# Another order in the queues of a fused adaLN, attention and mixture-of-experts kernel: warm products moved, splits later, gatings sooner

## The chip, the cores and the metric

The kernel runs on all 8 NeuronCores of one Trainium2 chip, in one launch. Each core takes one of the 8 batch entries (1024 tokens of 128 channels) and never talks to another; the weights are the same for all. The time is the device time of the slowest core, in microseconds. One profiled execution stands beside the timed runs; its profile is that of its slowest core, core 4.

Engines are named as the profile names them: PE is TensorE's matmul, PEld its weight load, DVE is VectorE, ACT ScalarE, POOL GpSimd, SP SyncE.

## The reference, cut to what matters

```python
mod = (silu(c) @ wmod)                       # six rows of 128: sa, ca, ga, sb, cb, gb
ga, gb = sign(ga) * max(|ga|, 0.25), sign(gb) * max(|gb|, 0.25)
h = layernorm(x) * (1 + ca) + sa             # "1"
q, k, v = h @ Wq, h @ Wk, h @ Wv             # 16 heads of 8
beta = sigmoid(h @ Wbeta + b_beta)
# per head: state = state * beta_t + k_t * sum(v_t);  o_t = sum(q_t) * state
z = h + o @ Wo + b_o
x = x + ga * (ln_g * layernorm(z) + ln_b)    # "z"
h = layernorm(x) * (1 + cb) + sb             # "2"
logits = (layernorm(h) * gamma + beta) @ gate_w.T    # "3"
comb = softmax(logits), the two largest of 8 kept
y = sum over e of comb[e] * (gelu(h @ w1[e].T) @ w2[e].T)
out = x + gb * y
```

All eight experts are computed for every token; `comb` is zero for six of them. Everything is float32 at the borders. The first product of the experts is done in three passes of split operands (high times high, high times low, low times high), but for experts 0 to 3 of the first group, which use whole float32.

## The kernel before, in words

A core's 1024 tokens are 8 tiles of 128, in three groups: A has 2 tiles, B 4, C 2. Each group runs through the same stages, and the groups follow each other as in a pipeline: normalization 1 (`stats`, `moments`, `add_epsilon`, `rstd`, `normalize`), `turn_n1` (transposes on PE), `modulate_h` (ACT), the projections `project_beta`, `project_v`, `project_k`, `project_q` (PE), `beta_root`, `vsum`, `beta` (ACT), `key_value`, `scan`, `read_state` (DVE), the sum z in PSUM (`z_from_h`, then `z_from_o`), its normalization (`center_z`, `residual_a`), normalization 2, `turn_n2`, three forms of h2 (`modulate_h2`, `round_h2`, `square_h2`), the router (`route`, then small steps on DVE), and for each of the eight experts `up` (two halves), `gelu`, `down`, `add_expert`.

Nothing plans at run time or at build time. Every engine has a queue written out by hand: a list of calls such as `up(A, 0, 0)` at the end of its block, and the engine carries them out strictly in that order. A step waits on semaphores for what it reads and for banks that it overwrites; whatever stands behind a waiting step waits too. The change is in these lists alone.

What the steps around the change do:

- `keep_warm(n)` on PE (line 1057) issues n products of 128 by 128 in bf16 on a constant into the PSUM bank of the first down. Their result is used by no one. The list of before has 89 of them, 34 at the start.
- `modulation_a` on PE (L1064) makes two of the six modulation rows, products of one column each; it needs `silu` from DVE (L828), which needs the small inputs' DMA. `modulation_b` (L1071) makes the other four.
- `split_w1(e)` on POOL (L350) makes the low half of expert e's up weights, after `round_w1` on ACT (L430) has made the high halves of two experts. The experts are split in the order 4, 5, 6, 7, 0, 1, 2, 3, since group A uses experts 0 to 3 whole. `up` waits for its expert's split.
- `gate_w2(e)` on POOL (L357) multiplies expert e's down weights with the gate row gb. `down(A, e)` waits for it.
- `rstd` on POOL (L344) is the power -1/2 of a variance; `normalize` and `residual_a` wait for it. `add_shift` (L371) makes x plus a shift row, for `residual_a`.
- `mean_part` on DVE (L635) prepares the bias for a `normalize` on ACT. The first normalization of A and the second of A are done on DVE (L627), the others on ACT (L444).

Banks: the projections of B and C use two banks in turn. beta and k share `ps1`, v and q share `ps0`, so

```python
def project_k(g):
    ...
    if g.k:
        pe.wait_ge(beta_tanh_done, nth(g))
def project_beta(g):
    ...
    if g.k > 1:
        pe.wait_ge(x2_done, g.k)
```

k of a group waits until `beta_root` has read beta, q until `vsum` has read v, and beta of C until `residual_a(B)` has read z of B from the same bank. The up products use three banks, the downs two.

Of the kernel before, what the change touches and what calls it, by code (L numbers as in the profile page):

```python
# [44 lines left out]
def adaln_moe_kernel(nc, x, small, wmod, attn, w1T, w2T, out):  # L45
# [7 lines left out]
    A, B, C = GROUPS  # L53

    with ExitStack() as ctx:
# [273 lines left out]
        def _(pool):  # L329
# [50 lines left out]
            split_w1(5)  # L380
            split_w1(6)
            rstd("2", A)
            rstd("1", C)
            add_shift(B)
            add_shift(C)
            split_w1(7)
            split_w1(0)
            gate_w2(0)
            gate_w2(1)
            gate_w2(2)  # L390
            gate_w2(3)
            rstd("z", B)
            rstd("3", A)
# [3 lines left out]
            rstd("2", B)  # L397
            rstd("z", C)
            gate_w2(4)
            gate_w2(5)  # L400
            rstd("3", B)
            rstd("2", C)
            gate_w2(6)
            gate_w2(7)
# [4 lines left out]
        def _(act):  # L409
# [99 lines left out]

            modulate_h(A)  # L510
            repeat_beta()
            repeat_heads(0)
            bias_h(A)
            repeat_heads(1)
# [7 lines left out]
            round_w1(1)  # L522
            bias_h(B)
            beta_root(B)
            round_w1(2)
            vsum(B)
            beta(B)
            round_w1(3)
            modulate_h2(A)
            square_h2(A)  # L530
            normalize("1", C)
            gelu(A, 0, 0)
            gelu(A, 0, 1)
            round_h2(A)
            gelu(A, 1, 0)
            gelu(A, 1, 1)
            gelu(A, 2, 0)
            modulate_h(C)
            bias_h(C)
            vsum(C)  # L540
            gelu(A, 2, 1)
            gelu(A, 3, 0)
            gelu(A, 3, 1)
            gelu(A, 4, 0)
            gelu(A, 4, 1)
            exp_root(A)
            beta_root(C)
            gelu(A, 5, 0)
            beta(C)
            gelu(A, 5, 1)  # L550
            normalize("2", B)
# [3 lines left out]
            square_h2(B)  # L555
            round_h2(B)
            modulate_h2(B)
            gelu(A, 7, 1)
            gelu(B, 0, 0)
            gelu(B, 0, 1)  # L560
            gelu(B, 1, 0)
            gelu(B, 1, 1)
            gelu(B, 2, 0)
            gelu(B, 2, 1)
            gelu(B, 3, 0)
            exp_root(B)
            normalize("2", C)
            gelu(B, 3, 1)
            gelu(B, 4, 0)
            modulate_h2(C)  # L570
            round_h2(C)
# [3 lines left out]
            square_h2(C)  # L575
            gelu(B, 6, 0)
            gelu(B, 6, 1)
# [3 lines left out]
            exp_root(C)  # L581
# [18 lines left out]
        def _(dve):  # L600
# [270 lines left out]
            def set_warm():  # L871
                nc.vector.memset(warm[:], 1.0).then_inc(warm_set, 1)  # L872
# [19 lines left out]
            set_warm()  # L892
            half_beta_bias()
            stats("1", A)
            fold_gamma()
            moments("1", A)
            silu_gate()
            silu()
            add_epsilon("1", A)
            modulation_a()  # L900
            normalize("1", A)
# [5 lines left out]
            add_epsilon("1", B)  # L907
            modulation_b()
            scan(A)
            sign_gates()  # L910
            read_state(A)
            size_gates()
            mean_part("1", B)
# [6 lines left out]
            center_z(A)  # L920
            center_gate()
            residual_a(A)
            moments("1", C)
            stats("2", A)
            add_epsilon("1", C)
            moments("2", A)
            add_epsilon("2", A)
            normalize("2", A)
            key_value(B)
            mean_part("1", C)  # L930
            scan(B)
            read_state(B)
            low_h2(A)
            stats("z", B)
            router_mean(A)
            moments("z", B)
            router_mean_square(A)
            add_epsilon("z", B)
            router_variance(A)
            center_z(B)  # L940
            router_epsilon(A)
            residual_a(B)
            scale_logits(A)
            stats("2", B)
            bias_logits(A)
            moments("2", B)
            sort_logits(A)
            add_epsilon("2", B)
# [6 lines left out]
            mean_part("2", B)  # L955
            exp_base(A)
            exp_square(A, 0)
            key_value(C)
            exp_square(A, 1)
            sum_exps(A)  # L960
            choose_exps(A)
            invert_sum(A)
            combine(A)
            scan(C)
            add_expert(A, 0)
            read_state(C)
            add_expert(A, 1)
            add_expert(A, 2)
            add_expert(A, 3)
            low_h2(B)  # L970
            stats("z", C)
            router_mean(B)
            moments("z", C)
            router_mean_square(B)
            router_variance(B)
            center_z(C)
            router_epsilon(B)
            add_epsilon("z", C)
            residual_a(C)
            stats("2", C)  # L980
            moments("2", C)
            add_epsilon("2", C)
            add_expert(A, 4)
            scale_logits(B)
            bias_logits(B)
            add_expert(A, 5)
            sort_logits(B)
            mean_part("2", C)
            below_top(B)
            index_top(B)  # L990
            add_expert(A, 6)
            exp_denominator(B)
            mark_top(B)
            exp_reciprocal(B)
            choose(B)
            exp_base(B)
            exp_square(B, 0)
            exp_square(B, 1)
# [352 lines left out]
```

## Time and profile before

| | |
|---|---|
| time, median of 3 runs | 88.72 us (88.1 to 88.94) |
| time of the profiled execution | 89.08 us |
| its span, core 4 (cores: 84.5 to 86.8) | 86.8 us |
| PE busy | 82.2 us, 609 instructions |
| DVE busy | 54.5 us, 260 instructions |
| ACT busy | 42.3 us, 98 instructions |
| POOL busy | 25.3 us, 41 instructions |
| DMA | 3.93 MB, nearly all in the first 15 us |

The span goes from a core's first to its last instruction; the time of the execution has 2.28 us besides. A float32 product shows as two instructions in the profile. A busy share is no statement on how fast PE works: the rows of its products must be read for their durations, and the cores must be compared with each other.

### The profile page before, as it was taken

The page shows a single profiled execution, that of the slowest core. Times are in us where ns is not written, and L with a number is a line of the kernel's source. Part 1 is how long each engine was busy: PE and PEld are TensorE (multiplying, and loading weights), DVE is VectorE, ACT ScalarE, POOL GpSimd, SP SyncE. Part 2 cuts the span into 40 slices and gives each one's busy share as a digit, 9 for nine tenths or more (in the row PEclk, how much of TensorE's full clock was granted, in tenths as well). Part 3 has the DMA queues.
Part 4 walks back from the last instruction along what each step waited for, and adds up shares of the span by engine and source line. Part 5 has one row for each costly group of instructions (what it writes and reads, how often), then busy time and mean ns, then how long its engine had stood idle before and what let it go on. Part 6 is the DMA issues. An engine that isn't in the chain of part 4 may idle for free.

```text
span 86.8 us, 1845 instructions; the slowest of 8 cores (84.5 to 86.8 us)
## 1 busy us (share of the span) xinstructions
PE 82.2 (95%) x609; PEld 74.5 (86%) x609; DVE 54.5 (63%) x260; ACT 42.3 (49%) x98; POOL 25.3 (29%) x41
## 2 busy tenths in 40 slices
PE   5979999999999999999999999999999999999970
PEld 5969898844969999899898899998998999999960
DVE  0044548796989898967569865663168785350370
ACT  4301554998963489990763920029405405619200
POOL 4030021698999974000597000000020000000000
PEclk9999999999999999999999999999999999999999
DMA  0989995000000000000000001000000002000001
GB/s 14 155 191 272 325 367 200 0 4 0 0 0 0 0 8 4 0 0 0 0 0 4 8 0 60 0 0 0 8 0 0 0 0 85 36 0 0 8 4 60
DMA packets 1737, 3.93 MB, mean 45 GB/s; under 512 B 320, under 2 KB 960, under 8 KB 1472
## 3 DMA queue, kind: packets, MB, share of 16 engines
q1 hardware_dynamic: 1584, 3.81, 15.0%
q8 instruction: 5, 0.08, 0.4%
q14 instruction: 4, 0.03, 0.2%
q10 hardware_dynamic: 144, 0.01, 0.1%
HBM read 3.29 MB, written 0.52 MB: 44 GB/s over the span
## 4 chain that ended last, share of the span: by engine, by line
PE 75%; DVE 6%; POOL 6%; issue 5%; DMA 4%; ACT 1%; DVEq 0%; POOLq 0%
PE down_ps L1198 33%; PE up_ps L1184 8%; PE up_ps L1185 8%; PE up_ps L1187 8%; DMA small_sb<-in_small 4%; PE down_ps L1057 3%; POOL w_lo L350 2%; PE ps L1051 2%; PE up_ps L1180 2%; DVE state_cm L652 2%; PE ps L1166 2%; POOL r L344 2%; PE ps L1144 2%; PE ps L1165 2%; PE ps L1047 1%
## 5 line engine op out<-in xcount | busy, mean ns | idle before, releaser
L1198 PE MATMUL down_ps<-w_gated,hidden_cm 128*128 128x128 f32 x256 | 30.8, 276 | 0.0
L507 ACT ACTIVATE hidden_cm<-up_ps 128x256 f32<-128x256 f32 (+1 forms) x48 | 20.9, 454 | 20.1 <-PE up_ps L1187 15.9
L1198 PEld LDWEIGHTS down_ps<-w_gated,hidden_cm 128*128 128x128 f32 x256 | 30.0, 192 | 0.4
L811 DVE SCALAR_TENSOR_TENSOR x_tm<-down_ps,comb_tm,x_tm 128x128 f32<-128x128 f32 x64 | 18.7, 344 | 16.1 <-PE down_ps L1198 16.1
L344 POOL TENSOR_TENSOR r<-ve,minus_half 128x2 f32<-128x2 f32 (+1 forms) x9 | 7.2, 804 | 28.3 <-DVE ve L709 17.3
L1184 PE MATMUL up_ps<-h_hi,w_hi 128*128 128x256 f32 (+1 forms) x40 | 14.5, 364 | 0.0
L1185 PE MATMUL up_ps<-h_hi,w_lo 128*128 128x256 f32 (+1 forms) x40 | 13.1, 327 | 0.0
L1187 PE MATMUL up_ps<-h_lo,w_hi 128*128 128x256 f32 (+1 forms) x40 | 13.1, 326 | 0.0
L1057 PE MATMUL down_ps<-warm 128*128 128x128 bf16 x89 | 9.1, 280 | 1.1 <-DVE warm L872 1.1
L1057 PEld LDWEIGHTS down_ps<-warm 128*128 128x128 bf16 x89 | 8.4, 134 | 1.2 <-DVE warm L872 1.1
L1187 PEld LDWEIGHTS up_ps<-h_lo,w_hi 128*128 128x128 f32 x40 | 7.5, 188 | 0.7
L1185 PEld LDWEIGHTS up_ps<-h_hi,w_lo 128*128 128x128 f32 x40 | 7.6, 190 | 0.6
L1184 PEld LDWEIGHTS up_ps<-h_hi,w_hi 128*128 128x128 f32 x40 | 7.6, 189 | 0.6
L350 POOL TENSOR_TENSOR w_lo<-w,w_hi 128x256 fp32r<-128x256 f32 x8 | 6.5, 842 | 0.0
L444 ACT ACTIVATE n_tm<-x_tm,nmr,r 128x128 f32<-128x128 f32 x12 | 5.0, 485 | 2.0 <-DVE nmr L635 2.0
L357 POOL TENSOR_TENSOR w_gated<-w,rows 128x256 f32<-128x256 f32 x8 | 5.8, 753 | 0.0
L480 ACT ACTIVATE h_cm<-ps,mods,scales 128x256 f32<-128x256 f32 (+1 forms) x3 | 1.9, 634 | 8.0 <-PE ps L1047 8.0
L344 POOL TENSOR_TENSOR r_z<-ve_z,minus_half 128x2 f32<-128x2 f32 (+1 forms) x3 | 2.4, 805 | 10.9 <-DVE ve_z L619 10.9
L1051 PE MATMUL ps<-h_cm,made_w 128*128 128x512 f32 (+1 forms) x12 | 4.9, 503 | 0.0
L607 DVE BATCH_NORM_STATS2 bn<-x_tm 128x6 f32<-128x128 f32 x16 | 3.6, 279 | 1.5 <-DMA x_tm<-in_x 1.5
L1180 PE MATMUL up_ps<-h_cm,w 128*128 128x256 f32 x16 | 4.0, 385 | 0.0
L1180 PEld LDWEIGHTS up_ps<-h_cm,w 128*128 128x128 f32 x16 | 2.8, 191 | 0.3
(127 smaller groups left out, 103.0 us busy)
## 6 DMA issues: line engine op xcount, KB each, us to landing
w<-in_w1T SPq DMA_DIRECT2D x1, 1024.0 KB, 9.5
w<-in_w2T SPq DMA_DIRECT2D x1, 1024.0 KB, 11.5
attn_in<-in_attn SPq DMA_DIRECT2D x1, 264.0 KB, 4.5
x_tm<-in_x SPq DMA_DIRECT2D x2, 128.0 KB, 6.3
x_tm<-in_x SPq DMA_DIRECT2D x1, 256.0 KB, 6.8
wmod_sb<-in_wmod SPq DMA_DIRECT2D x1, 256.0 KB, 6.9
out<-x_tm SPq DMA_DIRECT2D x2, 128.0 KB, 1.7
out<-x_tm SPq DMA_DIRECT2D x1, 256.0 KB, 2.1
```

The costliest lines, as they stand in the source:

```text
L344: nc.gpsimd.tensor_tensor(ln_r[ln][:, g.at_tiles], ln_ve[ln][:, g.at_tiles], minus_half[:, 0:g.tiles], ALU.pow).then_inc(r_done[ln], 1)
L350: nc.gpsimd.tensor_tensor(w1_lo[:, of_e], w1[:, of_e], w1_hi[:, of_e].bitcast(F32), ALU.subtract)\
L357: nc.gpsimd.tensor_tensor(w2_gated[:, e], w2[:, e], rows[:, GATE_B:GATE_B + 1, :].broadcast_to([P, 2, P]), ALU.mult)\
L507: nc.scalar.activation(hidden_of(g, e)[:, f], src, ACT.Gelu).then_inc(gelu_done, 1)
L811: ins = nc.vector.scalar_tensor_tensor(out=x2_tm[:, at], in0=down_ps[:, j % DOWN_BANKS, tile(t)], scalar=comb_tm[:, g.first_tile + t, e:e ...
L1051: return nc.tensor.matmul(dst[:, 0:g.n], weights, h_cm[:, g.tok], start=True, stop=True)
L1057: nc.tensor.matmul(down_ps[:, 0, 0:P], warm[:], warm[:], start=True, stop=True)
L1180: nc.tensor.matmul(dst, w1[:, w], h2_cm[:, g.tok], start=True, stop=True).then_inc(up_done, 1)
L1184: nc.tensor.matmul(dst, w1_hi[:, w], h2_hi[:, g.tok], start=True, stop=False)
L1185: nc.tensor.matmul(dst, w1_lo[:, w], h2_hi[:, g.tok], start=False, stop=False)
L1187: nc.tensor.matmul(dst, w1_hi[:, w], h2_lo[:, g.tok], start=False, stop=True).then_inc(up_done, 1)
L1198: ins = nc.tensor.matmul(down_ps[:, j % DOWN_BANKS, tile(t)], hidden_of(g, e)[:, f, tile(t)], w2_gated[:, e, f, :], start=f == 0, stop=f == 1)
```

## The change

The functions are untouched. The order of calls is another on POOL, ACT, DVE and PE, and `keep_warm` stands in ten places instead of seven, with 96 products instead of 89. A few lines of the diff for PE and POOL:

```diff
-            keep_warm(34)
+            keep_warm(44)
             modulation_a()
-            keep_warm(15)
+            keep_warm(8)
             turn_n1(A)
-            keep_warm(9)
-            project_k(A)
+            keep_warm(12)
             project_beta(A)
             project_v(A)
+            project_k(A)
             project_q(A)
...
             split_w1(4)
-            split_w1(5)
-            split_w1(6)
+            rstd("1", C)
+            gate_w2(0)
             rstd("2", A)
```

The opening of PE. Rows with `down_ps<-warm` are the warm products, L1064 is modulation_a, L1047 the turn of n1, L1051 the projections (`attn_in` holds k's weights, `made_w` those of the others), L1138 and L1144 the two parts of z, L1081 modulation_rows. Before:

```order
L1057 MATMUL down_ps<-warm 128x128 x34
L1064 MATMUL ps<-silu_c,wmod_sb 128x1 x2
L1057 MATMUL down_ps<-warm 128x128 x15
L1047 MATMUL up_ps<-ident,n_tm 128x128 x2
L1057 MATMUL down_ps<-warm 128x128 x9
L1051 MATMUL down_ps<-h_cm,attn_in 128x256
L1051 MATMUL up_ps<-h_cm,made_w 128x256 x3
L1071 MATMUL ps<-silu_c,wmod_sb 128x1 x4
L1138 MATMUL up_ps<-ident,hb_cm 128x128 x2
L1057 MATMUL down_ps<-warm 128x128 x15
L1144 MATMUL up_ps<-attn_in,o_cm 128x128 x2
```

The same stretch of the changed kernel:

```order
L1057 MATMUL down_ps<-warm 128x128 x44
L1064 MATMUL ps<-silu_c,wmod_sb 128x1 x2
L1057 MATMUL down_ps<-warm 128x128 x8
L1047 MATMUL up_ps<-ident,n_tm 128x128 x2
L1057 MATMUL down_ps<-warm 128x128 x12
L1051 MATMUL up_ps<-h_cm,made_w 128x256 x2
L1051 MATMUL down_ps<-h_cm,attn_in 128x256
L1051 MATMUL up_ps<-h_cm,made_w 128x256
L1071 MATMUL ps<-silu_c,wmod_sb 128x1 x4
L1138 MATMUL up_ps<-ident,hb_cm 128x128 x2
L1057 MATMUL down_ps<-warm 128x128 x8
L1144 MATMUL up_ps<-attn_in,o_cm 128x128 x2
```

Ten products more ahead of the modulation, seven fewer behind it, three more before the projections, k in third place, and seven fewer ahead of z_from_o(A). Further on, project_k(B) moves behind project_q(B), route(A) ahead of z_from_o(B), and two of the four ups that stood there behind it.

POOL from the shift of A on (L371 is add_shift, L350 split_w1, L344 rstd, L357 gate_w2), as a piece of the difference:

```order
 L371 TENSOR_TENSOR xb_tm<-x_tm,rows 128x256
-L350 TENSOR_TENSOR w_lo<-w,w_hi 128x256 x3
-L344 TENSOR_TENSOR r<-ve,minus_half 128x2 x2
-L371 TENSOR_TENSOR xb_tm<-x_tm,rows 128x512
-L371 TENSOR_TENSOR xb_tm<-x_tm,rows 128x256
-L350 TENSOR_TENSOR w_lo<-w,w_hi 128x256 x2
-L357 TENSOR_TENSOR w_gated<-w,rows 128x256 x4
-L344 TENSOR_TENSOR r_z<-ve_z,minus_half 128x4
+L350 TENSOR_TENSOR w_lo<-w,w_hi 128x256
+L344 TENSOR_TENSOR r<-ve,minus_half 128x2
+L357 TENSOR_TENSOR w_gated<-w,rows 128x256
+L344 TENSOR_TENSOR r<-ve,minus_half 128x2
```

Behind those follow gates 1 to 7, rstd("3", A), splits 5 to 7, and only then rstd("z", B); add_shift(B) comes behind that, and the splits of experts 0 to 3 behind rstd("z", C).

PE from the last ups of A on, where C is projected (L1184, L1185 and L1187 are the three passes of an up, L1198 is down). Now:

```order
L1051 MATMUL ps<-h_cm,made_w 128x256 x2
L1184 MATMUL up_ps<-h_hi,w_hi 128x256
L1185 MATMUL up_ps<-h_hi,w_lo 128x256
L1187 MATMUL up_ps<-h_lo,w_hi 128x256
L1051 MATMUL ps<-h_cm,attn_in 128x256
L1198 MATMUL down_ps<-w_gated,hidden_cm 128x128 x8
L1138 MATMUL ps<-ident,hb_cm 128x128 x2
L1198 MATMUL down_ps<-w_gated,hidden_cm 128x128 x4
L1144 MATMUL ps<-attn_in,o_cm 128x128 x2
L1047 MATMUL ps<-ident,n_tm 128x128 x4
```

The first row is project_q(C) and project_beta(C), and one up stands between them and project_k(C). Before, project_beta(C) stood three ups ahead of project_k(C), and project_q(C) after both.

On DVE, A's scan moves ahead of modulation_b, mean_part("1", C) ahead of normalize("2", A) and so out from between key_value(B) and scan(B), and small steps of the router change places with additions of experts. On ACT, round_w1 of all pairs moves ahead of vsum(B), and the gelus are interleaved with other steps of B and C in another way.

## Rows read from the trace of the kernel before

**Rows 1.** Page: busy us (share of span) of engines; granted TensorE clock in 40 slices.

```profile
PE 82.2 (95%) x609; PEld 74.5 (86%) x609; DVE 54.5 (63%) x260; ACT 42.3 (49%) x98; POOL 25.3 (29%) x41
PEclk9999999999999999999999999999999999999999
```

**Rows 2.** Chain of work that ended last, core 4: start us, us, what.

```profile
24.95 1.16 PE ps L1144 x8
...
27.66 0.89 PE down_ps L1198 x8
...
84.14 0.35 DVE x_tm L811
```

**Rows 3.** Spans of the cores and mean granted clock.

```profile
core 1: 85.2 us, clock 1.000
...
core 4: 86.8 us, clock 1.000
```

**Rows 4.** Timeline of PE, core 1, opening: start us, us, line, operation, tiles, count.

```profile
4.68 0.99 PE L1064 MATMUL ps<-silu_c,wmod_sb 128*128 128x1 f32 x4
5.53 1.63 PE L1057 MATMUL down_ps<-warm 128*128 128x128 bf16 x15
6.99 0.39 PE L1047 MATMUL up_ps<-ident,n_tm 128*128 128x128 f32 x2
...
8.13 0.67 PE L1051 MATMUL down_ps<-h_cm,attn_in 128*128 128x256 f32 x2 [0.24 <-ACT h_cm L452]
```

**Rows 5.** Timeline of PE, core 5, opening.

```profile
5.58 1.76 PE L1057 MATMUL down_ps<-warm 128*128 128x128 bf16 x15
...
8.52 1.19 PE L1051 MATMUL down_ps<-h_cm,attn_in 128*128 128x256 f32 x2
```

**Rows 6.** Timeline of PE, core 0, opening.

```profile
5.25 1.00 PE L1057 MATMUL down_ps<-warm 128*128 128x128 bf16 x15
```

**Rows 7.** Timeline of PE, core 4, opening.

```profile
5.34 0.98 PE L1064 MATMUL ps<-silu_c,wmod_sb 128*128 128x1 f32 x4 [0.47 <-DVE silu_c L828]
```

**Rows 8.** Timeline of DVE, core 1, 10 to 24 us.

```profile
10.92 0.16 DVE L844 TENSOR_SCALAR scales<-ps 128x1 f32<-128x1 f32 x1 [0.23 <-PE ps L1071]
...
11.06 0.68 DVE L652 TENSOR_TENSOR_SCAN state_cm<-beta_cm,kv_cm 128x256 f32<-128x256 f32 x1
...
11.92 0.42 DVE L658 TENSOR_TENSOR o_cm<-up_ps,state_cm 128x256 f32<-128x256 f32 x1
...
19.38 0.68 DVE L643 TENSOR_TENSOR kv_cm<-ps,vsum_cm 128x512 f32<-128x512 f32 x1
19.98 0.78 DVE L635 SCALAR_TENSOR_TENSOR nmr<-mv,r 128x2 f32<-128x2 f32 x1
20.68 1.82 DVE L652 TENSOR_TENSOR_SCAN state_cm<-beta_cm,state_cm,kv_cm 128x512 f32<-128x512 f32 x1
```

**Rows 9.** Timeline of PE, core 1, 12 to 24 us.

```profile
12.40 0.71 PE L1144 MATMUL up_ps<-attn_in,o_cm 128*128 128x128 f32 x4
...
15.90 1.94 PE L1051 MATMUL ps<-h_cm,made_w 128*128 128x512 f32 x4
...
21.17 1.89 PE L1180 MATMUL up_ps<-h_cm,w 128*128 128x256 f32 x8
23.28 1.16 PE L1144 MATMUL ps<-attn_in,o_cm 128*128 128x128 f32 x8 [0.22 <-DVE o_cm L658]
```

**Rows 10.** Timeline of POOL, core 1, 19 to 24 us.

```profile
19.46 1.96 POOL L371 TENSOR_TENSOR xb_tm<-x_tm,rows 128x512 f32<-128x512 f32 x2
21.38 2.33 POOL L350 TENSOR_TENSOR w_lo<-w,w_hi 128x256 fp32r<-128x256 f32 x2
```

**Rows 11.** Groups by form, core 4: count | busy us, mean ns of one | idle before.

```profile
L350 POOL TENSOR_TENSOR w_lo<-w,w_hi 128x256 fp32r<-128x256 f32 x8 | 6.5, 842 | 0.0
L357 POOL TENSOR_TENSOR w_gated<-w,rows 128x256 f32<-128x256 f32 x8 | 5.8, 753 | 0.0
L468 ACT ACTIVATE beta_tanh<-ps,half_b_beta 128x256 f32<-128x256 f32 x1 | 0.5, 458 | 0.0
```

More of the change, by code:

```diff
@@ L391, in _ @@
             gate_w2(3)
-            rstd("z", B)
-            rstd("3", A)
+            gate_w2(4)
+            gate_w2(5)
+            gate_w2(6)
+            gate_w2(7)
+            rstd("3", A)
+            split_w1(5)
+            split_w1(6)
+            split_w1(7)
+            rstd("z", B)
+            add_shift(B)
+            rstd("2", B)
+            add_shift(C)
+            rstd("z", C)
+            split_w1(0)
             split_w1(1)
@@ L396, in _ @@
             split_w1(3)
[L397 to L400, printed above, removed]
+            rstd("2", C)
             rstd("3", B)
-            rstd("2", C)
-            gate_w2(6)
-            gate_w2(7)
             rstd("3", C)
@@ L522, in _ @@
             round_w1(1)
-            bias_h(B)
[L524 to L528, printed above, removed]
+            round_w1(2)
+            round_w1(3)
+            vsum(B)
+            beta_root(B)
+            normalize("1", C)
+            beta(B)
+            bias_h(B)
+            square_h2(A)
             modulate_h2(A)
-            square_h2(A)
-            normalize("1", C)
+            round_h2(A)
             gelu(A, 0, 0)
             gelu(A, 0, 1)
-            round_h2(A)
             gelu(A, 1, 0)
@@ L537, in _ @@
             gelu(A, 2, 0)
+            gelu(A, 2, 1)
+            exp_root(A)
+            gelu(A, 3, 0)
             modulate_h(C)
+            gelu(A, 3, 1)
             bias_h(C)
[L540 to L543, printed above, removed]
             gelu(A, 4, 0)
             gelu(A, 4, 1)
-            exp_root(A)
-            beta_root(C)
+            vsum(C)
             gelu(A, 5, 0)
-            beta(C)
             gelu(A, 5, 1)
-            normalize("2", B)
             gelu(A, 6, 0)
@@ L907, in _ @@
             add_epsilon("1", B)
+            scan(A)
             modulation_b()
-            scan(A)
+            read_state(A)
             sign_gates()
-            read_state(A)
+            mean_part("1", B)
             size_gates()
-            mean_part("1", B)
             floor_gates()
@@ L1229, in _ @@
             up(A, 0, 1)
+            route(A)
+            z_from_o(B)
+            down(A, 0)
             up(A, 1, 0)
             up(A, 1, 1)
-            z_from_o(B)
-            route(A)
             up(A, 2, 0)
+            up(A, 2, 1)
+            down(A, 1)
+            up(A, 3, 0)
             turn_n1(C)
-            down(A, 0)
-            project_v(C)
-            down(A, 1)
-            up(A, 2, 1)
-            up(A, 3, 0)
             up(A, 3, 1)
@@ L1243, in _ @@
             up(A, 4, 1)
-            project_beta(C)
+            project_v(C)
             up(A, 5, 0)
@@ L1247, in _ @@
             up(A, 6, 0)
-            project_k(C)
             up(A, 6, 1)
             up(A, 7, 0)
-            z_from_h(C)
             project_q(C)
-            turn_n2(B)
+            project_beta(C)
             up(A, 7, 1)
+            project_k(C)
             down(A, 2)
             down(A, 3)
+            z_from_h(C)
+            down(A, 4)
             z_from_o(C)
-            route(B)
+            turn_n2(B)
+            down(A, 5)
+            down(A, 6)
+            down(A, 7)
             up(B, 0, 0)
             up(B, 0, 1)
+            route(B)
+            down(B, 0)
             up(B, 1, 0)
             up(B, 1, 1)
+            turn_n2(C)
             up(B, 2, 0)
-            down(A, 4)
-            down(A, 5)
             up(B, 2, 1)
             up(B, 3, 0)
-            down(A, 6)
             up(B, 3, 1)
             up(B, 4, 0)
-            down(A, 7)
-            down(B, 0)
+            up(B, 4, 1)
+            up(B, 5, 0)
+            route(C)
             down(B, 1)
+            up(B, 5, 1)
+            up(B, 6, 0)
             down(B, 2)
             down(B, 3)
-            turn_n2(C)
-            up(B, 4, 1)
-            up(B, 5, 0)
-            up(B, 5, 1)
-            up(B, 6, 0)
             down(B, 4)
-            route(C)
             down(B, 5)
@@ L1304, in _ @@
             up(C, 5, 1)
+            down(C, 4)
+            down(C, 5)
             up(C, 6, 0)
```

144 lines of the change are left out of this document (71 added, 73 removed).

## Prediction

> **What bounds the kernel now.** First I read the page: PE is busy 95% of the span, DVE 63% [rows 1]. So PE decides unless it waits. In the chain of the slowest core, 4, the sum of B's attention output (z_from_o(B)) starts at 24.95 and the last addition at 84.14 [rows 2]: 61.85 us of the span of 86.8 lie behind that start, nearly all of it products that the result needs. The change adds and removes none of these. What can move is the front: let T be the start of z_from_o(B).
>
> Then the cores. Core 1 ends after 85.2 us, core 4 after 86.8 [rows 3]. Core 1 has T at 23.28 [rows 9], and 85.2 - 23.28 = 61.9, the same rest: the whole difference between cores lies ahead of T. The timelines of PE show it. Fifteen warm products take 1.00 us in core 0, 1.63 in core 1, 1.76 in core 5 [rows 4 to 6]. Off a tail of about 0.16 that is 0.056 us a product in core 0 (128 columns at 2.4 GHz) and 0.107 in core 5 (1.2 GHz), although the clock column of the page is full throughout [rows 1]. Core 0 had risen to the upper level before these products, core 1 at their end (near 7.0), core 5 not even by project_k(A): its pair takes 1.19 us from 8.52, core 1's 0.67 from 8.13 [rows 4, 5]. Call the start of that first projection P: 8.13 in core 1, 8.5 to 9.2 in cores that are still at the lower level, where four projections cost more as well. The time is that of the slowest core, here 4, and it is one of these.
>
> What PE did before it rose or didn't: 34 dense products, then the modulation's products of one column, from 4.68 to 5.53 in core 1 and up to 5.58 in core 5, in which almost no column flows; core 4 besides waited for the silu until 5.34 [rows 4, 5, 7].
>
> **The opening.** Ten more products in front cost 10 x 0.107 = 1.07 us where the level is low: the modulation starts at 5.75 and not at 4.68. Core 4's wait for the silu is covered. Behind it stand 8 products for 15, so in a core that rises at 7.0, as core 1 did, the turn of n1(A) starts at 5.75 + 0.85 + 4 x 0.107 + 4 x 0.056 = 7.25 instead of 6.99 [rows 4]; P follows 1.14 later, 8.4. A core that rose by 5.2 loses nothing, as it waits for n1 there. One that rises only at 7.9 turns at 7.46, 0.2 slower, and has P near 8.8. I choose that the longer dense stretch makes every core rise before its projections, since five of eight did so with the shorter one. The slowest of eight then has P = 8.5, 0.37 above core 1's. This is the largest choice in the forecast.
>
> **Group A and the shift of B.** PE now projects beta, v, k, q and not k, beta, v, q: beta_root, vsum and with them kv(A) come one projection (0.45) earlier. On DVE modulation_b stood ahead of A's scan and waited for PE until 10.92 [rows 8]; now the scan fills that wait, and A's state is read at 11.07 on core 1's scale, not at 11.92. PE has 7 warm products less (0.39) ahead of z_from_o(A), and a wait for DVE behind them is gone too: 11.72 instead of 12.40 [rows 9]. mean_part("1", B) gains 0.85 less 0.19 for two small steps now ahead of it, and normalize, rows, turn and modulate of B follow: the projections of B start at 15.90 - 0.66 = 15.24 [rows 9].
>
> **Group B to T.** Two projections of B take 1.94 [rows 9], four 3.88; with three warm products (0.17) and the signal (0.13) K(B) is there at 19.42. kv(B) used to start at 19.38, held by n2(A) [rows 8]: of the 0.66 nothing is left here, since K is now the last of the four. What is won is the step between kv and scan: mean_part("1", C), 0.78 there, has moved ahead. The scan starts at 20.1 and not at 20.68, T is at 22.74 and not at 23.28: -0.54. PE gets there at the same time: z_from_h(B) from 20.1 (0.97), two ups (0.43 each: four took 1.89 with a tail of 0.19, rows 9), route(A) (0.8, two such ups' worth) make 22.74. POOL's part is no bound: split, rstd("1", C), gate_w2(0), rstd("2", A) end near 18.1, n2(A) follows at 18.7, ahead of K.
>
> One more thing counts here. B's scan took 1.82 us for 512 columns, A's 0.68 for 256 [rows 8]: 0.5 more than twice A's, and POOL's additions into xb ran at just that time, 19.46 to 21.4 [rows 10]. I keep 1.82 for the new scan, since the gate_w2 steps (0.75 each, rows 11) run there one behind the other; the bounds are 1.3 and 2.0. The Trainium skill ("SBUF — State Buffer", section "Who interferes with whom") says that an instruction of VectorE with two inputs in SBUF and one of GpSimd that reads SBUF shut each other out: the second waits for the whole of the other. By that the scan would start up to 0.75 late and then last 1.3. The trace's 1.82 agrees, and T would hardly change, as PE itself is busy up to 22.74.
>
> **Behind T.** PE has now done route(A) and not two ups ahead of T: +0.07. Then the cover of POOL's moved steps, on core 1's scale. From T PE does z_from_o(B) 1.0, down 0.9 [rows 2], four ups 1.74, down 0.9, two ups and a turn 1.1, two split ups 0.7, project_v(C) 0.55: up(A, 5, 0) wants split 5 at 29.6. POOL: gates 1 to 7 5.3 and the scan's time 1.2 behind 18.1, rstd("3", A) 0.7, splits 5 to 7 at 0.84 [rows 11]: ready from 26.1 on. rstd("z", B) 1.0 and add_shift(B) 1.3 end near 30.1, residual_a(B) at 31.2; project_beta(C), behind it, is reached 2.3 later than up(A, 5, 0), at 31.9. n2(B) is there near 36.4 (rstd("2", B) and 1.6 of normalize), wanted at 37.3. split_w1(0) waits for rstd("z", C) and ends near 40.1, wanted by up(B, 0, 0) at 40.6. So these moves cost nothing, but only 0.5 to 3 us of cover hold them. On PE one place is bare: project_k(C) needs the bank that beta_root(C) reads, and between project_beta(C) and it stands one up only, three products of 256 columns, 0.36. Root 0.46 [rows 11] and signals 0.25 are 0.71, so PE waits 0.35. Downs stand in more and smaller groups; bounds for all behind T are -0.4 (products alone would fill about 57.8 of the 59 us, so joints hold 1.3) and +0.8. I take 0.07 + 0.35 = +0.42. Warm products outside the opening fall from 55 to 52, and each fills a wait or stands in the 0.66.
>
> **The sum.** 8.5 + (22.74 - 8.13) = 23.11 for T, + 61.85 + 0.42 = a span of 85.4. The profiled execution took 89.08 us with a span of 86.8, 2.28 outside: 85.4 + 2.28 = 87.7, 1.4 below it. The median of the three runs is 88.72, the lowest 88.1; against the median the forecast is 1.2% less. About 1% is what a measurement of this kernel can tell from no change, so 87.83 is the bound to faster and the forecast lies just inside.
>
> **Rivals.**
> A. One core in eight still rises only behind the projections of A. For it: the sparse stretch is as long as before, only later, and cores 1 and 5 did the same products at nearly the same times, yet only one rose. Then P is 9.3, four projections cost 0.46 more, T = 9.3 + 14.61 + 0.46 = 24.4, span 86.7, time 89.0, or 88.4 as a median where half of the runs are so: no change. Chance 0.22. The Trainium skill ("TensorE: Matmul & The Clock Gate", Part 1) says that the number of products that run at the lower rate differs from run to run of one kernel; by that this would strike some executions and spare others.
> B. Nothing behind T is bare, the joints save 0.4, every core rises in time: span 84.6, time 86.9, faster by 2%. Against it: K(C)'s 0.35 comes straight from the queue. Chance 0.13.
> C. Slower: POOL's queue becomes the bound. rstd("z", B) now stands behind seven gates, rstd("3", A) and three splits, and all of B and C behind it, down to split_w1(0), on which the first up of B waits with 0.5 of cover. If DVE shuts POOL out for 0.3 more in each of some 12 steps, it is 3.6 late, less 0.5 to 1.5 of cover: PE waits 2.1 to 3.1, time 89.8 to 90.8. It decides from 1.5 of lateness on. For it: two splits beside the scan took 2.33 [rows 10], against 0.84 for a mean one [rows 11]. Against it: fewer DVE steps with two inputs in SBUF stand there now. Chance 0.15.
> My forecast has 0.50, with times from 87.2 to 88.2.
>
> Faster by over 1%: 0.35 of the forecast's 0.50, and B: 0.48. Within 1%: its other 0.15 and A: 0.37. Slower: C, 0.15. The range takes in the forecast, B, A and a little of what lies between A and C: 86.8 to 89.2.
>
> **What would show it.** Right: no core's first projection pair above 0.75 us; spans of the cores within 0.8 us; T near 23.1 in the slowest; A's scan right behind its kv; some 0.35 of waiting before project_k(C). Wrong: a pair of 1.19 in any core (A); PE waiting before up(B, 0, 0) or project_beta(C) for what POOL ends (C); no wait at project_k(C) (B).

## The result: 0.9% faster, by another split between opening and middle than forecast

| | before | changed |
|---|---|---|
| median, 14 runs each | 88.81 us (88.1 to 89.03) | 87.91 us (87.76 to 89.72) |
| ratio (95% interval) | | 0.9906 (0.9889 to 0.9922) |
| profiled execution | 89.08 us | 87.79 us |
| its span, and the cores' spans | 86.8 us, 84.5 to 86.8 | 85.6 us, 84.6 to 85.6 |

The intervals in this document leave out, on each side, every execution over 1.5% above the quickest of its kernel; the medians count all. The forecast was 87.7 us with a range from 86.8 to 89.2. The time lies in it; as a ratio, 0.9% falls just inside "within 1%", which had 0.37, and not in "faster by over 1%", which had 0.48.

The page of the changed kernel, engines and clock, and its cores:

```profile
PE 80.6 (94%) x616; PEld 73.8 (86%) x616; DVE 55.0 (64%) x260; ACT 42.9 (50%) x98; POOL 26.5 (31%) x41
...
PEclk9999999999999999999999999999999999999998
```

```profile
core 0: 85.6 us, clock 0.996
...
core 4: 85.3 us, clock 1.000
```

PE has 7 instructions more and yet 1.6 us less of busy time [rows 1]: the products run quicker in the opening. Core 4, the slowest before at 86.8 [rows 3], now takes 85.3. The timeline of PE in core 0, now the slowest, shows why. Its first six rows answer to [rows 4, 5]; below them stand z_from_o(A), V, Q and K of B, turn_n2(A), z_from_h(B) and T, as in [rows 9]:

```profile
1.06 4.88 PE L1057 MATMUL down_ps<-warm 128*128 128x128 bf16 x44 [1.06 <-DVE warm L872]
5.72 0.91 PE L1064 MATMUL ps<-silu_c,wmod_sb 128*128 128x1 f32 x4
6.50 0.61 PE L1057 MATMUL down_ps<-warm 128*128 128x128 bf16 x8
6.94 0.39 PE L1047 MATMUL up_ps<-ident,n_tm 128*128 128x128 f32 x2
7.16 0.83 PE L1057 MATMUL down_ps<-warm 128*128 128x128 bf16 x12
8.07 1.10 PE L1051 MATMUL up_ps<-h_cm,made_w 128*128 128x256 f32 x4
...
11.66 0.66 PE L1144 MATMUL up_ps<-attn_in,o_cm 128*128 128x128 f32 x4
...
15.41 1.94 PE L1051 MATMUL ps<-h_cm,made_w 128*128 128x512 f32 x4
17.18 0.33 PE L1057 MATMUL down_ps<-warm 128*128 128x128 bf16 x3
17.42 1.10 PE L1051 MATMUL ps<-h_cm,made_w 128*128 128x512 f32 x2
18.35 1.02 PE L1051 MATMUL ps<-h_cm,attn_in 128*128 128x512 f32 x2
...
19.98 0.44 PE L1047 MATMUL ps<-ident,n_tm 128*128 128x128 f32 x2 [0.55 <-DVE n_tm L627]
...
20.68 1.13 PE L1138 MATMUL ps<-ident,hb_cm 128*128 128x128 f32 x8
...
23.37 1.14 PE L1144 MATMUL ps<-attn_in,o_cm 128*128 128x128 f32 x8
```

The 44 products take 4.88 us, the lower level to their end, but the 8 behind the modulation take 0.61, 0.056 each off a tail of 0.16: the upper level. P, the first projection, is at 8.07, T at 23.37. All eight cores rose before their projections; P lies between 7.28 and 8.09 and is the start of project_beta(A), which now comes first. Before, cores 4, 5 and 7 were still low there and had P at 9.13, 8.52 and 8.64.

Now read it by differences. T - P was 15.15 in core 1 before [rows 4, 9]; it is 15.30. Span less T (below: the rest) was 61.9; it is 62.2. So against a core that had risen, everything that was gained was gained ahead of P, and the new order behind it cost about half a microsecond. In core 4 before, whose first projections ran at the lower level, T - P was 15.82; that loss is gone too, and it belongs to the opening. PE shows one new wait in that stretch, 0.55 for DVE's n_tm. DVE and POOL of the same core show what made it:

```profile
16.93 0.75 DVE L619 TENSOR_SCALAR ve<-mv 128x2 f32<-128x2 f32 x1
...
18.50 1.43 DVE L627 TENSOR_SCALAR n_tm<-x_tm,mv,r 128x128 f32<-128x128 f32 x2 [0.75 <-POOL r L344]
19.85 0.68 DVE L643 TENSOR_TENSOR kv_cm<-ps,vsum_cm 128x512 f32<-128x512 f32 x1
20.62 1.67 DVE L652 TENSOR_TENSOR_SCAN state_cm<-beta_cm,state_cm,kv_cm 128x512 f32<-128x512 f32 x1
```

```profile
16.93 0.73 POOL L357 TENSOR_TENSOR w_gated<-w,rows 128x256 f32<-128x256 f32 x1
17.76 0.70 POOL L344 TENSOR_TENSOR r<-ve,minus_half 128x2 f32<-128x2 f32 x1
18.43 5.94 POOL L357 TENSOR_TENSOR w_gated<-w,rows 128x256 f32<-128x256 f32 x7
```

Before the change, core 1:

```profile
17.03 0.66 DVE L619 TENSOR_SCALAR ve<-mv 128x2 f32<-128x2 f32 x1
...
17.87 0.17 DVE L619 TENSOR_SCALAR ve<-mv 128x2 f32<-128x2 f32 x1
...
18.86 0.60 DVE L627 TENSOR_SCALAR n_tm<-x_tm,mv,r 128x128 f32<-128x128 f32 x2 [0.82 <-POOL r L344]
```

Gate 0 and the variance of 2 columns for rstd("2", A) start together at 16.93, and the little step takes 0.75 us, where it took 0.17. rstd("2", A) then starts 0.6 late. n2(A), 0.60 before, takes 1.43 beside gates 1 to 7. K(B) was done at 19.37; kv(B) waits until 19.85. Something of the kind cost time before as well, though less: the variance step of C, just ahead of A's in DVE's queue, took 0.66 beside a split, and kv(B) started 0.4 behind the end of K(B), held by n2(A).

### The profile page after: what moved, and what is told of

Its sections match the earlier page's. It is cut to its first block, busy times and chain, and to the rows that moved or that the text cites. A ratio compares the mean times of both kernels' runs of the same rounds, so it can differ in the third digit from the quotient of the medians.

```text
span 85.6 us, 1859 instructions; the slowest of 8 cores (84.6 to 85.6 us)
## 1 busy us (share of the span) xinstructions
PE 80.6 (94%) x616; PEld 73.8 (86%) x616; DVE 55.0 (64%) x260; ACT 42.9 (50%) x98; POOL 26.5 (31%) x41
## 4 chain that ended last, share of the span: by engine, by line
PE 81%; POOL 7%; issue 4%; DVE 2%; ACT 2%; DVEq 0%; POOLq 0%
PE down_ps L1198 34%; PE up_ps L1184 8%; PE up_ps L1185 8%; PE up_ps L1187 8%; PE down_ps L1057 7%; PE up_ps L1180 4%; POOL r L344 3%; PE ps L1051 2%; PE ps L1166 2%; PE ps L1138 2%; PE ps L1165 2%; PE ps L1144 2%; PE ps L1047 2%; ACT beta_tanh L468 1%; DVE n_tm L627 1%
## 5 line engine op out<-in xcount | busy, mean ns | idle before, releaser
L1198 PE MATMUL down_ps<-w_gated,hidden_cm 128*128 128x128 f32 x256 | 31.4, 276 | 0.0
L1198 PEld LDWEIGHTS down_ps<-w_gated,hidden_cm 128*128 128x128 f32 x256 | 30.1, 192 | 0.5 <-issue 0.2
L1184 PE MATMUL up_ps<-h_hi,w_hi 128*128 128x256 f32 (+1 forms) x40 | 14.6, 366 | 0.0
L344 POOL TENSOR_TENSOR r<-ve,minus_half 128x2 f32<-128x2 f32 (+1 forms) x9 | 7.7, 856 | 21.7 <-DVE ve L619 11.9
L1185 PE MATMUL up_ps<-h_hi,w_lo 128*128 128x256 f32 (+1 forms) x40 | 13.1, 327 | 0.0
L1187 PE MATMUL up_ps<-h_lo,w_hi 128*128 128x256 f32 (+1 forms) x40 | 13.1, 327 | 0.0
L1187 PEld LDWEIGHTS up_ps<-h_lo,w_hi 128*128 128x128 f32 x40 | 7.5, 188 | 0.7
L1184 PEld LDWEIGHTS up_ps<-h_hi,w_hi 128*128 128x128 f32 x40 | 7.6, 189 | 0.6
L1185 PEld LDWEIGHTS up_ps<-h_hi,w_lo 128*128 128x128 f32 x40 | 7.6, 190 | 0.6
L357 POOL TENSOR_TENSOR w_gated<-w,rows 128x256 f32<-128x256 f32 x8 | 6.7, 866 | 0.0
L350 POOL TENSOR_TENSOR w_lo<-w,w_hi 128x256 fp32r<-128x256 f32 x8 | 6.1, 789 | 0.0
L1051 PE MATMUL ps<-h_cm,made_w 128*128 128x512 f32 (+1 forms) x12 | 4.7, 496 | 0.0
L344 POOL TENSOR_TENSOR r_z<-ve_z,minus_half 128x2 f32<-128x2 f32 (+1 forms) x3 | 2.4, 805 | 6.3 <-DVE ve_z L619 6.2
L627 DVE TENSOR_SCALAR n_tm<-x_tm,mv,r 128x128 f32<-128x128 f32 x4 | 2.0, 550 | 1.7 <-POOL r L344 1.7
L1047 PE MATMUL ps<-ident,n_tm 128*128 128x128 f32 x14 | 2.5, 280 | 0.6 <-DVE n_tm L627 0.6
```

The costliest lines, as they stand in the source:

```text
L344: nc.gpsimd.tensor_tensor(ln_r[ln][:, g.at_tiles], ln_ve[ln][:, g.at_tiles], minus_half[:, 0:g.tiles], ALU.pow).then_inc(r_done[ln], 1)
L350: nc.gpsimd.tensor_tensor(w1_lo[:, of_e], w1[:, of_e], w1_hi[:, of_e].bitcast(F32), ALU.subtract)\
L357: nc.gpsimd.tensor_tensor(w2_gated[:, e], w2[:, e], rows[:, GATE_B:GATE_B + 1, :].broadcast_to([P, 2, P]), ALU.mult)\
L1051: return nc.tensor.matmul(dst[:, 0:g.n], weights, h_cm[:, g.tok], start=True, stop=True)
L1184: nc.tensor.matmul(dst, w1_hi[:, w], h2_hi[:, g.tok], start=True, stop=False)
L1185: nc.tensor.matmul(dst, w1_lo[:, w], h2_hi[:, g.tok], start=False, stop=False)
```

## The experiments: opening, lock and order taken apart

My theory: the opening carries the whole gain, and POOL's gatings, drawn in front of rstd("2", A) and beside n2(A), shut DVE out and took back what the shorter group A had won. The rivals: the new order helps by itself (the opening is incidental); or POOL's queue is late behind T as well.

**The opening alone** (the kernel before with the new opening; k(A) stays first).

```diff
-            keep_warm(34)
+            keep_warm(44)
             modulation_a()
-            keep_warm(15)
+            keep_warm(8)
             turn_n1(A)
-            keep_warm(9)
+            keep_warm(12)
```

> The queues of before with only the opening of the change (44, 8 and 12 warm products for 34, 15 and 9). Theory 'clock': what the change gained is the slow cores' gain, the new orders give nothing on balance. Then the slowest core has P near 8.2, T = P + 15.15 = 23.35, a span of 85.3 and 87.6 us, ratio to before 0.986 to 0.991, and no core has a first projection pair above 0.75 us. Theory 'order': the earlier group A and the shorter way to B's scan carry the gain; then this kernel is between 88.2 and 88.8.

Measured: 87.99 us (87.41 to 88.03) against 88.67, 0.8% less by the medians; ratio 0.9947 (0.9913 to 0.9982). That falls short of the 87.6 of the theory. No core was low, T - P was 15.15 to 15.18 in the slowest ones, the rest 62.0. P reached 8.70 in core 7, later than in the changed kernel. Its PE and DVE tell why:

```profile
6.54 0.85 PE L1057 MATMUL down_ps<-warm 128*128 128x128 bf16 x8
7.51 0.44 PE L1047 MATMUL up_ps<-ident,n_tm 128*128 128x128 f32 x2
```

```profile
6.72 0.16 DVE L839 TENSOR_SCALAR scales<-ps 128x1 f32<-128x1 f32 x1 [2.07 <-PE ps L1064]
6.79 0.15 DVE L840 COPY mods<-ps 128x1 f32<-128x1 f32 x1
6.86 0.59 DVE L627 TENSOR_SCALAR n_tm<-x_tm,mv,r 128x128 f32<-128x128 f32 x2
```

In the old order DVE reads modulation_a's result, which is now later, ahead of normalizing A. In the changed kernel n1 stands first (5.81) and PE turns it at 6.94. That swap on DVE, which the description of the change above does not name, is the one other edit that the opening needs.

**The old opening** (the changed kernel with 34, 15 and 9).

```diff
-            keep_warm(44)
+            keep_warm(34)
             modulation_a()
-            keep_warm(8)
+            keep_warm(15)
             turn_n1(A)
-            keep_warm(12)
+            keep_warm(9)
```

> The changed kernel with the opening of before (34, 15 and 9). Theory 'clock': in most executions one core or more is at the lower level in its first projections again (pair of 1.19 us), and the time is back at 88.6 to 89.0. Theory 'order': 88.0 to 88.3, since the queues behind keep their gain.

Measured: 88.38 (87.73 to 90.29) against 88.67; ratio 0.9982 (0.9942 to 1.0021), no difference that can be told, and between what the two theories said. Seven cores had P from 7.25 to 8.10. Core 1 was low through all 15 products and rose only in its first projections, and its span of 86.3 set the time:

```profile
5.81 1.76 PE L1057 MATMUL down_ps<-warm 128*128 128x128 bf16 x15
...
8.75 1.25 PE L1051 MATMUL up_ps<-h_cm,made_w 128*128 128x256 f32 x4
```

Without the new opening the new order wins nothing that can be measured.

**24 products in front** (the changed kernel).

```diff
-            keep_warm(44)
+            keep_warm(24)
```

> The changed kernel with 24 warm products in front instead of 44 (8 and 12 behind, as it has). Theory 'clock': with a short dense stretch more cores are still at the lower level in their first projections (pair 1.19 us or more), at least one core in nearly every execution; P 8.5 to 9.2 in those, T 24 to 24.5, time 88.6 to 89.3. Rival 'n1': the number in front does not matter as n1 sets the turn; then P falls to 7.3 to 7.9 in all cores and the time to 87.3.

Measured: 88.92 (88.29 to 100.66) against 88.66, 0.3% more by the medians; ratio 1.0062 (1.0017 to 1.0108), in which only 5 of the 29 executions of the kernel before stand. The changed kernel was 1.0% below the kernel before by its medians. Seven of eight cores were low at their projections. Core 3, then core 0, which rose:

```profile
6.94 1.49 PE L1057 MATMUL down_ps<-warm 128*128 128x128 bf16 x12
8.22 2.02 PE L1051 MATMUL up_ps<-h_cm,made_w 128*128 128x256 f32 x4
```

```profile
6.13 0.83 PE L1057 MATMUL down_ps<-warm 128*128 128x128 bf16 x12
7.04 1.10 PE L1051 MATMUL up_ps<-h_cm,made_w 128*128 128x256 f32 x4
```

The same instructions, 0.9 us more for two projections, and T at 24.55 against 22.34. P of the low cores was 7.72 to 8.31, earlier than the 8.5 to 9.2 expected, since fewer products stand ahead of it; T - P was 15.45 to 16.38 in them, and 15.30 in core 0. With 34 in front, three of eight cores were low in the profiled execution of before and one of eight in that of the old opening; with 44, none in any of the ten profiled executions with that opening.

**The opening with n1 moved** (the opening alone, and on DVE `normalize("1", A)` ahead of `modulation_a`).

```diff
-            modulation_a()
             ...
+            modulation_a()
```

> The queues of before with the new opening of PE and, on DVE, normalize 1 of A ahead of modulation_a. Theory: with 44 products in front the modulation ends at 6.3 or later, and n1(A), which stood behind it on DVE, made the turn wait (6.65 to 7.17 in the run with the opening alone). With n1 ahead of it the turn starts right behind the 8 products: P of a core that starts its modulation at 5.72 is 8.0 to 8.2 instead of 8.35 to 8.7, T - P stays at 15.15, time 87.3 to 87.6, so 0.4 below the opening alone and below the whole change. Rival: P is bound elsewhere; 87.9 to 88.0 again.

Measured: 87.48 (87.19 to 87.61); the kernel before beside it 88.66 (87.14 to 89.0), 1.3% less by the medians. The ratio, 0.9969 (0.9926 to 1.0011), shows no difference by itself, but only 5 of the 29 executions of the kernel before stand in it. All 12 of this run were quicker than 27 of those 29. T - P is 15.15 and 15.16 in the slowest cores (7.96 to 23.12 in core 6), the rest 62.0. By the medians these four edits give 1.2 us, at least the 0.9 of the whole change.

**Group A undone** (the changed kernel with k(A) first and the scan of A behind modulation_b again).

```diff
             add_epsilon("1", B)
-            scan(A)
             modulation_b()
+            scan(A)
...
+            project_k(A)
             project_beta(A)
             project_v(A)
-            project_k(A)
             project_q(A)
```

> The changed kernel with group A's two moves undone: k, beta, v, q on PE and modulation_b ahead of the scan on DVE. Theory: they brought the projections of B 0.43 earlier; undone, T - P is 15.3 + 0.4 = 15.7 and the time 88.2 to 88.4. Rival: what binds T is POOL's chain (lock on the variance and n2) at its own times, and less than 0.15 changes.

Measured: 88.53 (88.37 to 89.56) against 88.66; ratio 1.0032 (0.9989 to 1.0075), on the same 5 of 29. T - P is 15.91 in core 0 (7.83 to 23.74) and 15.90 in core 1. The DVE rows of core 0 answer to [rows 8]:

```profile
10.62 0.16 DVE L844 TENSOR_SCALAR scales<-ps 128x1 f32<-128x1 f32 x1 [0.22 <-PE ps L1071]
...
10.77 0.68 DVE L652 TENSOR_TENSOR_SCAN state_cm<-beta_cm,kv_cm 128x256 f32<-128x256 f32 x1
```

So group A's new order is worth 0.6 us, more than the 0.4 expected here and close to the 0.66 of the forecast, and all the rest of the reordering between P and T costs 15.9 - 15.15 = 0.75 us on balance.

**Gate 0 behind rstd("2", A)** (the changed kernel, one swap on POOL).

```diff
-            gate_w2(0)
             rstd("2", A)
+            gate_w2(0)
```

> The changed kernel with one swap on POOL: rstd of 2 A ahead of gate_w2(0). Theory 'lock': the variance step of 2 A waited for gate 0 (0.75 against 0.16 us), so rstd, n2(A) and kv(B) come 0.45 to 0.65 earlier (kv is bound by K(B) then), although the second piece of n2(A) still meets a gate. T - P 14.85 to 15.0. Rival: the step is slow for another reason; T - P stays at 15.3.

Measured: 87.45 (87.16 to 87.7) against 88.79; ratio 0.9858 (0.9835 to 0.9881), 0.5% better than the changed kernel's ratio, with intervals apart. DVE, core 0:

```profile
16.81 0.17 DVE L619 TENSOR_SCALAR ve<-mv 128x2 f32<-128x2 f32 x1
...
17.80 1.43 DVE L627 TENSOR_SCALAR n_tm<-x_tm,mv,r 128x128 f32<-128x128 f32 x2 [0.76 <-POOL r L344]
19.30 0.69 DVE L643 TENSOR_TENSOR kv_cm<-ps,vsum_cm 128x512 f32<-128x512 f32 x1
```

The little step is back at 0.17, n2(A) starts at P + 9.84 and not P + 10.43, T - P is 14.82 (7.96 to 22.78), and the rest stays at 62.2. n2(A) still takes 1.43 beside the gates, but K(B), done at P + 11.30, is now the later one. The place of one instruction of POOL decides 0.5 us.

**All gatings behind n2(A)** (the changed kernel, one wait on POOL).

```diff
             rstd("2", A)
+            pool.wait_ge(n2_done, 1)
             gate_w2(1)
```

> The changed kernel, but POOL waits for the normalization 2 of A before gate_w2(1). Theory 'lock': the second of the two tensor_scalar pieces of n2(A), 0.78 us in the changed kernel against 0.34 alone, waited for POOL's gate; without the gate beside it the two take 0.60, kv(B) starts 0.45 earlier (bound by K(B) then), T is 0.4 to 0.5 earlier, time 0.4 lower than the changed kernel (87.3 to 87.5). Rival 'K': kv(B) is bound by project_k(B) anyway: no more than 0.1 is won. Rival 'gates late': POOL's 0.6 of delay shows in rstd z of B and costs it again.

Measured: 88.08 (87.74 to 89.05) against 88.67, 0.7% less by the medians; ratio 0.9948 (0.9917 to 0.9979). n2(A) takes 0.60 again and T - P is 14.81 in core 0. Only half of the theory holds, though: the rest grew to 85.9 - 23.15 = 62.75. In core 0:

```profile
30.61 1.13 DVE L678 SCALAR_TENSOR_TENSOR x_tm<-ps,r_z,xb_tm 128x128 f32<-128x128 f32 x4 [1.37 <-POOL xb_tm L371]
...
33.67 1.32 DVE L812 SCALAR_TENSOR_TENSOR x_tm<-down_ps,comb_tm,x_tm 128x128 f32<-128x128 f32 x4
```

DVE stands 1.37 us at residual_a(B) for POOL's add_shift(B), and behind it in DVE's queue wait the router's last steps of A and the first addition, which frees a bank that PE wants for its next down. The wait is as long as in the changed kernel (1.38), since POOL holds the steps ahead of it as well; what grew is the distance from T: residual_a(B) starts at T + 7.46 and not T + 6.76, the downs behind K(C) at T + 11.23 and not T + 10.79. T came 0.5 sooner, but POOL did not: add_shift(B) starts at P + 20.85, in the changed kernel at P + 20.64. (In the profiled execution, 88.63 us, core 4 is the slowest for another reason: `attn_in` landed late and P was 8.97.)

**POOL's order rearranged** (the changed kernel: rstd("2", A), the wait for n2(A), gates 0 to 3, add_shift(B), gate 4, rstd("3", A), splits 5 and 6, rstd("z", B), split 7, gates 5 to 7).

```diff
-            gate_w2(0)
             rstd("2", A)
+            pool.wait_ge(n2_done, 1)
+            gate_w2(0)
...
+            add_shift(B)
             gate_w2(4)
-            gate_w2(5)
...
             rstd("z", B)
-            add_shift(B)
+            split_w1(7)
+            gate_w2(5)
```

> The changed kernel with another order on POOL alone: rstd of 2 A ahead of every gate_w2, a wait for n2(A) behind it, add_shift(B) behind gates 0 to 3, gates 5 to 7 behind the splits. Theory 'lock and POOL queue': without a gate beside them, the variance of 2 A (0.75 us in the changed kernel) and the second piece of n2(A) (0.78) take 0.15 and 0.34; kv(B) is then bound by K(B) and starts P + 11.3 instead of P + 11.8, T is near P + 14.8 instead of P + 15.3; residual_a(B) no longer waits 1.38 us for xb(B), so that the first addition of A and with it down(A, 2) come in time, and the rest behind T stays at 62.1. Time 87.3 to 87.5. Rival 'something else takes it': T - P falls but the rest grows by the same amount again, as where POOL waits for n2(A) alone (62.75); then 87.8 to 88.1.

Measured: 87.58 (87.46 to 87.73) against 88.79; ratio 0.9869 (0.9849 to 0.9888). T - P 14.82, rest 62.1 in core 1. The loss behind T is gone. Against the single swap of gate 0 (0.9858) nothing is won, as kv(B) starts at P + 11.34 in both, right behind K(B).

**beta(C) ahead of q(C)**, in the changed kernel, then on top of POOL's order.

```diff
-            project_q(C)
             project_beta(C)
+            project_q(C)
```

> The changed kernel with project_beta(C) ahead of project_q(C). The prediction's own term: PE waits 0.35 for beta_root(C) in front of project_k(C), since one up only covers it; with q as a second cover (0.43) the wait is gone, and the time falls by 0.3 (87.5 to 87.7). Rival: beta(C) itself would then wait for residual_a(B), which ends at 31.2 in the trace of the changed kernel while PE gets there at 32.0, so no wait; or DVE's kv(C), behind additions of A, takes the gain: then no change.

> The same, and project_beta(C) ahead of project_q(C). Theory: beta(C) first alone gained nothing because down(A, 2) then waited for the first addition of A, which waited for residual_a(B) and POOL's xb(B); with that gone the 0.3 us ahead of project_k(C) count in full: the rest behind T is 61.7, the time 87.0 to 87.2. Rival: PE then waits at the next place; as e5.

Alone: 87.87 (87.67 to 91.02) against 88.67; ratio 0.9945 (0.9912 to 0.9978). By the medians that is 0.9% less, as in the changed kernel, so the 0.3 expected did not come. The wait before project_k(C) is gone, yet the downs behind it begin 0.69 behind K(C)'s start (core 2, 33.48 and 34.17), not 0.50 as in the changed kernel, and take 2.02 and not 1.95. By the queues they need the bank that A's first addition frees. The first two additions start at 33.46 and take 1.32 together, so the first ends near 34.12, just ahead of the downs. On top of POOL's order: 87.0 (86.83 to 87.7); ratio 0.9816 (0.9785 to 0.9847), another 0.5% less, T to the end 61.8, 0.3 less than with POOL's order alone. In core 2 residual_a(B) no longer waits for POOL, and the first addition comes sooner relative to T:

```profile
29.02 1.13 DVE L678 SCALAR_TENSOR_TENSOR x_tm<-ps,r_z,xb_tm 128x128 f32<-128x128 f32 x4
...
32.65 1.33 DVE L812 SCALAR_TENSOR_TENSOR x_tm<-down_ps,comb_tm,x_tm 128x128 f32<-128x128 f32 x4
```

The 0.3 us of this edit could be had only once the other wait, right behind it, was shorter too.

**K(B) not last** (on top of the last: PE projects beta, v, k, q of B without the four warm products; on ACT beta_root(B) ahead of vsum(B), and normalize("1", C) behind the forms of h2(A)).

```diff
-            project_v(B)
             project_beta(B)
-            keep_warm(3)
-            project_q(B)
+            project_v(B)
             project_k(B)
-            keep_warm(1)
+            project_q(B)
```

> The same, and group B's front in another order: beta, v, k, q on PE without the four warm products among them, and on ACT beta_root, vsum, beta, bias_h of B ahead of normalize 1 of C. Theory: K(B) is ready 0.9 us earlier (it is third, and its wait for beta_root is covered by v), kv(B) at P + 10.4, and then PE itself is the bound: turn of n2(A), z_from_h(B), two ups, route(A) end near P + 14.2. T is 0.5 to 0.6 earlier than with the POOL order alone: 86.4 to 86.7. Rival: n2(A) is late enough (P + 10.3) or the scan meets the gates of POOL again, and only 0.1 to 0.2 is won.

Measured: 86.69 (86.63 to 87.03) against 88.79; ratio 0.9786 (0.9764 to 0.9809), the best of all, 2.1% under the kernel before and 1.2% under the changed one. In core 3:

```profile
17.75 1.10 PE L1052 MATMUL ps<-h_cm,attn_in 128*128 128x512 f32 x2 [0.17 <-ACT beta_tanh L469]
```

```profile
18.15 0.60 DVE L628 TENSOR_SCALAR n_tm<-x_tm,mv,r 128x128 f32<-128x128 f32 x2 [0.75 <-POOL r L344]
18.89 0.69 DVE L644 TENSOR_TENSOR kv_cm<-ps,vsum_cm 128x512 f32<-128x512 f32 x1
```

K(B), third and not last, ends at 18.85, and kv(B) follows it, 10.57 behind P and not 11.78; n2(A) had ended at 18.75. T - P is 14.29 (8.32 to 22.61).

## Why the prediction was right, and where it was not

**What bounds the kernel, and the opening.** Right in kind. Products and P behaved as said: the longer dense stretch makes every core rise before its projections. The two experiments with the old opening and with 24 in front bear it out from the other side: one core and seven cores were low again. Rival A, one core still low, did not come with 44. The size was off: P of the slowest core 8.5 forecast, 8.07 measured, 0.4 too much. Part of this is the one execution: in the eight other profiled ones with this opening and n1 moved, the highest P of the eight cores was 7.96 to 8.97, 8.33 in the middle, and in the highest three (8.66, 8.74, 8.97) PE waited for h of A. The spans of the cores lay within 1.0 us, where 0.8 was said. Two things were missed. PE had risen by the 8 products in every core (by 6.5 in core 0, not near 7.0 as core 1 before), and n1 no longer stood behind modulation_a on DVE; with that swap undone P was 8.65 and 8.70.

**Group A.** Right: the state of A is read at P + 2.94, as forecast, and z_from_o(A) starts at P + 3.59, as forecast. The next link missed by 0.23: V(B) starts at P + 7.34 and not P + 7.11. rstd("1", B) on POOL takes 0.45 longer than before. It ran beside A's scan before too, but had started 0.29 ahead of it [rows 8]; now the scan starts 0.06 ahead. In core 0:

```profile
10.23 0.69 DVE L652 TENSOR_TENSOR_SCAN state_cm<-beta_cm,kv_cm 128x256 f32<-128x256 f32 x1
```

```profile
10.29 1.46 POOL L344 TENSOR_TENSOR r<-ve,minus_half 128x4 f32<-128x4 f32 x1 [4.51 <-DVE ve L619]
```

Before, core 1:

```profile
10.77 1.01 POOL L344 TENSOR_TENSOR r<-ve,minus_half 128x4 f32<-128x4 f32 x1 [5.29 <-DVE ve L619]
```

With group A undone, core 0 again, it is first again (the scan at 10.77) and back at its length:

```profile
10.48 1.01 POOL L344 TENSOR_TENSOR r<-ve,minus_half 128x4 f32<-128x4 f32 x1 [4.52 <-DVE ve L619]
```

mean_part("1", B), which needs it, ran at P + 3.70 and not at P + 3.54 as the forecast has it: 0.16 of the 0.23. The rest are small delays on ACT behind it.

**Group B to T.** This is the step that failed: "POOL's part is no bound", with n2(A) at 18.7, ahead of K(B). On P's scale I had n2(A) start at P + 10.57 and last 0.60. It started at P + 10.43 and lasted 1.43, so that PE turned it at P + 11.91 and began z_from_h(B) at P + 12.61, where P + 11.97 was forecast; from there to T it took 2.69 and 2.64. T - P became 15.30, not 14.61. The K projection itself was on time, done at P + 11.30 as forecast, though by luck: V(B) started 0.23 late, and the four projections with their three warm products took 3.96, where 4.18 had been counted. I had weighed the lock between VectorE and GpSimd for the scan alone, where it hardly matters, and not for the two steps on whose ends rstd and PE's turn depend. The Trainium skill ("SBUF — State Buffer", section "Who interferes with whom") names tensor_scalar among the operations that, in some forms, can block and be blocked by GpSimd, and the rows agree: 0.75 for 0.16, 1.43 for 0.60, and both back to their length once the gatings stood elsewhere. The scan's 1.82 became 1.67, within its bounds.

**Behind T.** +0.35 at project_k(C) was forecast, 0.29 to 0.31 is there; rest 62.27 forecast, 62.2 measured. In the changed kernel, core 0:

```profile
33.66 0.67 PE L1051 MATMUL ps<-h_cm,attn_in 128*128 128x256 f32 x2 [0.29 <-ACT beta_tanh L468]
```

The cover for POOL's moved steps was nearly enough, but "these moves cost nothing" holds for PE only where it was read. residual_a(B) waits 1.38 for add_shift(B) and ends at 31.26, as the forecast had it (31.2):

```profile
30.13 1.13 DVE L677 SCALAR_TENSOR_TENSOR x_tm<-ps,r_z,xb_tm 128x128 f32<-128x128 f32 x4 [1.38 <-POOL xb_tm L371]
```

I had checked project_beta(C) behind it, which is not late, and not the additions of A behind it in DVE's own queue. Those set a second limit just behind K(C)'s, which is why removing K(C)'s wait alone brought nothing. Of rival C this is the mechanism, a POOL queue that sets the pace, without its size. Rival B, no bare place, is refuted by K(C)'s wait; its 86.9 was reached only by the last two reorderings above (87.0 and 86.69).

**The sum.** 8.5 + 14.61 = 23.11 for T; 8.07 + 15.30 = 23.37 came. The errors of -0.43 and +0.69 leave +0.26; with 62.2 behind, the span is 85.6 and not 85.4, and with 2.19 outside it 87.8 and not 87.7. The total was near by luck, because two steps missed in opposite directions. With the opening alone forecast rightly it would have been 8.07 + 14.61 + 62.27 + 2.28 = 87.2.

What stays open: how much of the 0.75 that the reordering costs between P and T belongs to each POOL step. One swap returns 0.48 and the wait for n2(A) 0.49, but not their sum, since K(B) is the next limit: it is done at P + 11.30, 0.5 later than before (P + 10.81), since it is now the last of the four. Which of ACT's and PE's edits in the last experiment does what was not taken apart. And why one core rises later than another with the same instructions no run explains.

## What to carry to other kernels

When a kernel's time is that of its slowest core, compare the cores before reading any chain. Here a dense stretch long enough to raise the clock of every core, with the one swap that it needs, was worth 1.2 us, as much as all that the reorderings behind it could win over the changed kernel (87.91 to 86.69). Filler moved from behind a sparse stretch to ahead of it costs what the filler lasts, and here it still paid.

When work of GpSimd is drawn forward into another engine's gaps, look at which steps of VectorE, however small, run beside it, and whether a reciprocal root or a transpose hangs on their end. And a step whose own consumer is in time can still hold up what stands behind it in the queue of the engine that waits for it.

## What the runs showed of the chip that was not expected

- A step of VectorE on two columns beside one of GpSimd's multiplications of 128 by 256 takes 0.75 us, and 0.17 without it. A normalization of 128 by 128 on VectorE, whose only large input is one tensor, takes 0.78 beside them for the second piece of n2(A) in the chain of the changed kernel:

```profile
19.16 0.78 DVE n_tm L627
```

- n2 of two pieces takes 0.60 when the neighbour on POOL is only another rstd, as before the change.
- How long a step takes can depend on which of two neighbours starts first. GpSimd's rstd of four columns took 1.01 in all 32 cores of the four profiles in which it started ahead of VectorE's scan of A, and 1.44 to 1.47 in all 72 of the nine in which the scan started about 0.05 ahead of it; the scan took 0.68 or 0.69 in both.
- The level of TensorE's clock differs from core to core and from run to run at the same instruction: with 44 products in front the last of them end between 4.9 and 5.9 us. The granted clock of the profile reads full there in low cores too (1.00 from 5.0 to 9.5 us in core 5 before, with products at 0.107 us); only the products' own durations show the level.
